# Row-maximum scores of an attention kernel in pairs of 64-row tiles, with a new order of loads

**Profiler page.** One profiled execution on the slowest core, in us unless ns is written; L12 is line 12 of the kernel. 1 busy time (PEld: TensorE's weight loads), 2 busy tenths in 40 slices (PEclk: granted clock), 3 DMA queues, 4 the chain that ended last, 5 costly groups with the idle time before them and its releaser, 6 DMA issues.

```text
span 1025.9 us, 12926 instructions
## 1 busy us (share of the span) xinstructions
PE 782.8 (76%) x3564; PEld 331.8 (32%) x3564; DVE 749.7 (73%) x1205; ACT 471.1 (46%) x546; POOL 323.2 (32%) x383
## 2 busy tenths in 40 slices
PE   5668999999999999796947994490776666678572
PEld 3212232233232323234635773230222222224221
DVE  3766888888888888655501121778999999998758
ACT  2335767677667676472412231485333323331442
POOL 3213400001100000000671453106977777660000
PEclk9567999999999999895878998695898999899776
DMA  4451111111111111212013342102553444420131
GB/s 132 137 193 30 35 33 32 31 29 29 31 30 35 31 33 29 64 38 60 29 52 83 97 123 75 36 13 95 185 183 127 171 133 164 143 102 1 42 80 43
DMA packets 50470, 77.19 MB, mean 75 GB/s; under 512 B 10420, under 2 KB 29287, under 8 KB 50439
## 3 DMA queue, kind: packets, MB, share of 16 engines
q1 hardware_dynamic: 45826, 70.93, 22.3%
q0 software_dynamic: 2304, 4.74, 1.4%
q10 hardware_dynamic: 2308, 1.15, 0.4%
HBM read 57.29 MB, written 16.16 MB: 72 GB/s over the span
## 4 chain that ended last, share of the span: by engine, by line
PE 35%; DVE 24%; DMA 15%; issue 14%; POOL 4%; SPq 3%; ACT 3%; DVEq 0%; ACTq 0%; POOLq 0%
DMA arena<-arena 12%; PE pair L1452 7%; PE pair L1363 7%; DVE arena L1233 7%; PE pair L1373 7%; DVE arena L1227 5%; PE pair L1544 4%; PE pair L1555 4%; POOL slot_x_d L612 3%; DVE arena L972 3%; SPq L393 1%; DVE xnum L278 1%; PE pair L1702 1%; DVE ln_stats L266 1%; PE pair L1604 1%
## 5 line engine op out<-in xcount | busy, mean ns | idle before, releaser
L972 DVE TENSOR_REDUCE arena<-pair 128x1 f32<-128x512 f32 x512 | 320.5, 683 | 68.4 <-PE pair L1363 67.8
L714 ACT ACTIVATE arena<-pair 128x1024 f32<-128x1024 f32 x256 | 248.3, 1021 | 157.6 <-PE pair L1373 157.6
L1373 PE MATMUL pair<-arena 99*128 99x512 bf16 x512 | 195.2, 389 | 30.3 <-DMA arena<-arena 30.0
L1363 PE MATMUL pair<-arena 96*128 96x512 bf16 x512 | 204.3, 402 | 6.8 <-DMA arena<-k_parts_d 5.2
L674 POOL TENSOR_TENSOR arena<-arena 128x1024 f32<-128x1024 f32 x64 | 150.0, 2354 | 50.9 <-DVE arena L1227 49.5
L1227 DVE TENSOR_TENSOR_SCAN arena<-pair,arena 128x1024 f32<-128x1024 f32 x64 | 145.6, 2276 | 2.7 <-POOL arena L674 2.7
L868 ACT ACTIVATE pair<-arena,alog 128x1024 f32<-128x1024 f32 x64 | 71.5, 1118 | 149.2 <-DVE arena L1227 149.1
L1452 PE MATMUL pair<-arena 128*32 128x512 f32 x1024 | 138.1, 612 | 0.6 <-ACT arena L714 0.6
L1662 PE MATMUL pair<-arena,ident 128*128 128x512 f32 x256 | 128.7, 627 | 11.7 <-DVE arena L1239 11.7
L519 POOL TENSOR_TENSOR arena<-arena 128x8 bf16<-128x8 f32 x32 | 6.4, 201 | 336.5 <-DVE arena L977 336.5
L1363 PEld LDWEIGHTS pair<-arena 96*128 96x128 bf16 x512 | 50.4, 99 | 160.4 <-DVE arena L972 108.6
(11 more groups left out here) (256 smaller groups left out, 810.2 us busy)
## 6 DMA issues: line engine op xcount, KB each, us to landing
arena<-b_rows_d SPq DMA_DIRECT2D x64, 512.0 KB, 3.7
arena<-q_parts_d SPq DMA_DIRECT2D x32, 144.0 KB
arena<-k_parts_d SPq DMA_DIRECT2D x32, 144.0 KB
arena<-in_L_ffn_w SPq DMA_DIRECT2D x16, 256.0 KB, 3.0
arena<-xT SPq DMA_DIRECT2D x48, 64.0 KB, 2.0
slot_x_d<-zero SPq DMA_DIRECT2D x4, 645.0 KB, 5.1
arena<-slot_x_d SPq DMA_DIRECT2D x8, 322.5 KB, 3.6
head_out_d<-arena SPq DMA_DIRECT2D x126, 18.0 KB
```

The costliest lines, as they stand in the source:

```text
L714: sc.activation(probs[:, kt % NPROB, :], st_pair[kt % 2][:, :], ACT.Exp, scale=SCALE)\
L972: v.reduce_max(mx[:, mslot, n // 2, n % 2:n % 2 + 1], ring_bank[k % 3], AX).then_inc(s_("ring_read"), 1)
L1363: t.matmul(ring_bank[k % 3], qbuf[0:96, slot, (n // 2) * P:(n // 2 + 1) * P], kbuf[0:96, slot, (n % 2) * CH:(n % 2 + 1) * CH], start=True, ...
L1373: return t.matmul(st_pair[kt % 2][:, h * CH:(h + 1) * CH], kbuf[0:99, slot, kt * P:(kt + 1) * P], qbuf[0:99, slot, h * CH:(h + 1) * CH], s ...
```

**Starting point.**

| | us |
|---|---|
| median of 3 runs | 1026.84 (1024.73 to 1027.51) |
| the profiled execution | 1027.66 |
| its span, first to last instruction | 1025.9 |
| TensorE busy (matmuls) | 782.8 |
| VectorE busy | 749.7 |
| ScalarE busy | 471.1 |
| GpSimd busy | 323.2 |

**Reference program.**

```
q = split_heads(holo_linear(x, basis_q, phase_q, amp_q))
k = split_heads(holo_linear(x, basis_k, phase_k, amp_k))
v = split_heads(holo_linear(x, basis_v, phase_v, amp_v))
attn = jnp.einsum('bhqd,bhkd->bhqk', q, k) * scale
attn = jax.nn.softmax(attn, axis=-1)
out = jnp.einsum('bhqk,bhkd->bhqd', attn, v)
```

**Change tried.**

- Row-maximum scores: product over 64 of the 72 rows (the product of both third parts is left out of the row maximum; the scores that are exponentiated keep all 72), the first half of the keys in array rows 0 to 63 from `qbuf` and `kbuf`, the second half in rows 64 to 127 from new buffers `q2` and `k2`. The two matmuls of a query tile are issued back to back (`s_pair`) and wait together for two banks. On TensorE a pair stands ahead of an even key tile's two matmuls and behind an odd one's.
- `load_unit` has six DMAs for two. GpSimd loads `q2` and `k2` with four DMAs per unit (`load_twin`), for units 0 to 3 at the start and for unit u + 4 behind the split of the maximum in unit u.
- SyncE's unit: loads, the head stores of unit u - 1, then the maximum of unit u + 1. The 22 weight loads stand ahead of `store_parts(0)`. The eight zero-row stores are issued by ScalarE behind its copies of V.
- The unit loops of TensorE and VectorE are written out in full; SyncE's first four units are.

```diff
+TOP = 8 * HD
+UNIT_LOADED, TWIN_LOADED = 6 * 16, 4 * 16
+ALL_UNITS = UNITS // 4 * UNIT_LOADED
...
+        q2 = ar(4 * L // 2).bitcast(BF16).rearrange("p (s n) -> p s n", s=4)
+        k2 = ar(4 * CH // 2).bitcast(BF16).rearrange("p (s n) -> p s n", s=4)
...
-            def load_unit(u, slot):
-
-                for buf, parts, ap in ((qbuf, q_parts_d, [[L, 3 * HD], [0, 3], [1, L]]),
-                                       (kbuf, k_parts_d, [[0, 3], [L, 3 * HD], [1, L]])):
-                    sp.dma_start(buf[0:ROWS, slot, :], bass.AP(tensor=parts.tensor, offset=u * HD * 3 * L, ap=ap))\
-                        .then_inc(s_(f"unit_loaded{slot}"), 16)
...
-            sp.wait_ge(s_("constants_ready"), 1)
-            for k in range(4):
-                sp.dma_start(slot_x_d[k * (SLOTS // 4):(k + 1) * (SLOTS // 4), :].rearrange("(p r) c -> p (r c)", p=P),
-                             zero[:, :]).then_inc(s_("rows_zeroed"), 16)
-            for k in range(4):
-                sp.dma_start(picked_d[k * (NTOK // 2):(k + 1) * (NTOK // 2), :].rearrange("(p r) c -> p (r c)", p=P),
-                             zero[:, 0:NTOK // 2 // P * C]).then_inc(s_("rows_zeroed"), 16)
...
                 sp.dma_start(dst, src).then_inc(s_("net_loaded"), 16)
...
+            store_parts(0)
+            sp.wait_ge(s_("parts_stored0"), 4 * 16)
+            sp.wait_ge(s_("qk_cleared"), 1)
+            def load_unit(u, slot):
+                for dst, parts, at, ap in (
+                        (qbuf[0:48, slot, :], q_parts_d, 0, [[L, 2 * HD], [0, 3], [1, L]]),
+                        (kbuf[0:48, slot, :], k_parts_d, 0, [[0, 2], [L, 3 * HD], [1, L]]),
+                        (qbuf[48:TOP, slot, :], q_parts_d, 2 * HD * L, [[L, HD], [0, 2], [1, L]]),
+                        (kbuf[48:TOP, slot, :], k_parts_d, 0, [[3 * L, HD], [L, 2], [1, L]]),
+                        (qbuf[TOP:ROWS, slot, :], q_parts_d, 2 * HD * L, [[L, HD], [1, L]]),
+                        (kbuf[TOP:ROWS, slot, :], k_parts_d, 2 * L, [[3 * L, HD], [1, L]])):
+                    sp.dma_start(dst, bass.AP(tensor=parts.tensor, offset=u * HD * 3 * L + at, ap=ap))\
+                        .then_inc(s_(f"loaded{slot}"), 16)
...
+            for u in range(3):
+                load_unit(u, u)
+            store_parts(1)
+            load_max(MAXT_READ, 0, 0)
             sp.wait_ge(s_("parts_stored1"), 4 * 16)
-            def unit(i, s, last):
+            def unit(i, s, last, first=False):
                 u = 4 * i + s
                 if not (last and s > 0):
                     sp.wait_ge(s_("st_done"), KT * u + 1)
                     load_unit(u + 3, (s + 3) % 4)
+                if not (first and s == 0):
+                    store_head(u - 1, (s - 1) % 2)
                 if not (last and s == 3):
                     load_max(LAST_READ if last and s == 2 else MAXT_READ + ITEMS * (u + 1), (s + 1) % 4, (s + 1) % 2)
-                store_head(u, s % 2, range(1) if last and s == 3 else range(2))
+                else:
+                    store_head(u, s % 2, range(1))
                 if last and s == 1:
...
+            def load_twin(u, slot):
+                for dst, parts, at, ap in (
+                        (q2[TOP:TOP + 48, slot, :], q_parts_d, 0, [[L, 2 * HD], [0, 3], [1, L]]),
+                        (k2[TOP:TOP + 48, slot, :], k_parts_d, CH, [[0, 2], [L, 3 * HD], [1, CH]]),
+                        (q2[TOP + 48:P, slot, :], q_parts_d, 2 * HD * L, [[L, HD], [0, 2], [1, L]]),
+                        (k2[TOP + 48:P, slot, :], k_parts_d, CH, [[3 * L, HD], [L, 2], [1, CH]])):
+                    pool.dma_start(dst, bass.AP(tensor=parts.tensor, offset=u * HD * 3 * L + at, ap=ap))\
+                        .then_inc(s_(f"twin_loaded{slot}"), 16)
...
+            pool.wait_ge(s_("parts_stored0"), 4 * 16)
+            for u in range(2):
+                load_twin(u, u)
             pool.wait_ge(s_("v_copied"), 4)
             stage_v(0, 0).then_inc(s_("v_staged"), 1)
...
+            for u in range(2, 4):
+                load_twin(u, u)
             ch.mark(g.memset(ones_b[:], 1.0))
             ch.mark(g.memset(zero[:], 0.0))
...
                     split_max(u + 2, s % 2, c or At(base + 4 * u))
-
+                if not last:
+                    load_twin(u + 4, s)
+            pool.wait_ge(s_("parts_stored1"), 4 * 16)
             for s in range(4):
                 unit(0, s, False, ch)
...
+            act.wait_ge(s_("constants_ready"), 1)
+            for k in range(4):
+                act.dma_start(slot_x_d[k * (SLOTS // 4):(k + 1) * (SLOTS // 4), :].rearrange("(p r) c -> p (r c)", p=P),
+                             zero[:, :]).then_inc(s_("rows_zeroed"), 16)
+            for k in range(4):
+                act.dma_start(picked_d[k * (NTOK // 2):(k + 1) * (NTOK // 2), :].rearrange("(p r) c -> p (r c)", p=P),
+                             zero[:, 0:NTOK // 2 // P * C]).then_inc(s_("rows_zeroed"), 16)
...
-            with dve.Fori(0, UNITS // 4 - 1) as i:
+            for i in range(UNITS // 4):
                 for s in range(4):
-                    unit(i, s, False)
-            for s in range(4):
-                unit(UNITS // 4 - 1, s, True)
+                    unit(i, s, i == UNITS // 4 - 1)
...
+            def ring_wait(item):
+                if item >= 3:
+                    pe.wait_ge(s_("ring_read"), item - 2)
+            def s_pair(slot, qt, item):
+                ring_wait(item + 1)
+                t.matmul(ring_bank[item % 3], qbuf[0:TOP, slot, qt * P:(qt + 1) * P], kbuf[0:TOP, slot, 0:CH],
+                         start=True, stop=True).then_inc(s_("ring_full"), 1)
+                t.matmul(ring_bank[(item + 1) % 3], q2[TOP:P, slot, qt * P:(qt + 1) * P], k2[TOP:P, slot, :],
+                         start=True, stop=True).then_inc(s_("ring_full"), 1)
+            def max_T(m, mslot, item):
                 pe.wait_ge(s_("max_split"), m + 1)
-                ring_wait(item0, k)
-                t.matmul(ring_bank[k % 3][0:24, 0:P], mparts[:, mslot, :], ident_b[:], start=True, stop=True)\
+                ring_wait(item)
+                t.matmul(ring_bank[item % 3][0:24, 0:P], mparts[:, mslot, :], ident_b[:], start=True, stop=True)\
                     .then_inc(s_("ring_full"), 1)
...
+            def score_pass(v, slot, item, maxT_slot):
+                pe.wait_ge(s_(f"loaded{slot}"), UNIT_LOADED)
+                pe.wait_ge(s_(f"twin_loaded{slot}"), TWIN_LOADED)
+                for qt in range(KT):
+                    if 2 * qt == T_AT and maxT_slot is not None:
+                        max_T(v - 1, maxT_slot, item)
+                        item += 1
+                    s_pair(slot, qt, item)
+                    item += 2
...
-                item0 = 33 + ITEMS * u
+                item = 33 + ITEMS * u
                 v_slot, u1_slot = (s + 2) % 4, (s + 1) % 4
                 scores = not (last and s >= 2)
                 if scores:
-                    pe.wait_ge(s_(f"unit_loaded{v_slot}"), 32 * (i + (1 if s < 2 else 2)))
-                k = 0
+                    pe.wait_ge(s_(f"loaded{v_slot}"), UNIT_LOADED * (i + (1 if s < 2 else 2)))
+                    pe.wait_ge(s_(f"twin_loaded{v_slot}"), TWIN_LOADED * (i + (1 if s < 2 else 2)))
                 for j in range(KT):
-                    for h in range(2):
-                        n = 2 * j + h
-                        if n == T_AT and not (last and s == 3):
-                            max_T(u + 1, (s + 1) % 2, item0, k)
-                            k += 1
-                        if scores:
-                            s_half(v_slot, n, item0, k)
-                            k += 1
-                        if last and s == 3 and j >= KT - 2:
-                            continue
-
-                        if h == 0:
-                            if j == KT - 2:
-                                pe.wait_ge(s_(f"max_loaded{u1_slot}"), 16 * (i + (1 if s < 3 else 2)) + 16)
-                            pe.wait_ge(s_("exp_done"), KT * u + j + 1)
-                        ins = st_half(s if j < KT - 2 else u1_slot, (j + 2) % KT, h)
-                        if h == 1:
-                            ins.then_inc(s_("st_done"), 1)
+                    if 2 * j == T_AT and not (last and s == 3):
+                        if not scores:
+                            pe.wait_ge(s_("ring_read"), item)
+                        max_T(u + 1, (s + 1) % 2, item)
+                        item += 1
+                    if scores and j % 2 == 0:
+                        s_pair(v_slot, j, item)
+                        item += 2
+                    if not (last and s == 3 and j >= KT - 2):
+                        if j == KT - 2:
+                            pe.wait_ge(s_(f"max_loaded{u1_slot}"), 16 * (i + (1 if s < 3 else 2)) + 16)
+                        pe.wait_ge(s_("exp_done"), KT * u + j + 1)
+                        for h in range(2):
```

(56 more changed lines are left out.)

35 lines of the change are left out of this document (1 added, 34 removed).

**Outcome.** The edit saved 4.7% of the run time.

| | before | after |
|---|---|---|
| median of runs on one chip | 1027.17 us (4 runs, 1024.73 to 1032.3) | 979.38 us (4 runs, 979.2 to 980.15) |
| profiled execution (its span) | 1027.66 us (1025.9) | 980.15 us (978.5) |
| pass 0 begins, pass 1 ends | 37.70, 58.62 | 39.97, 63.42 |
| passes 3 to 29, one unit | 12.03 | 10.98 |
| pass 31 ends, rest of the span | 443.57, 582.3 | 394.97, 583.5 |

The ratio is 0.953 (95% interval 0.9493 to 0.9567). 975 was predicted, 952 to 1010 as the range. The numbers of the last three lines come from the timelines.

What follows compares the result with a forecast made beforehand. TensorE was taken to set the pace, VectorE close behind. End of pass 31: 58.62 + 5.6 + 0.9 + 30 x 10.9 = 392.1 against 443.57, -51.5, so about 975 us; range 952 to 1010.

Steps and rivals of the forecast that it cites:

- Reading of the profile before: Steady attention stretch: 12.03 us a unit, TensorE setting the pace; 24 us above 30 such units put down to two stalls.
- SyncE's order: Head stores before the maximum's load: new order removes 0.48 us a unit and the 5.97 us stall near the last units.
- Start of the queue: Zero-row stores and 22 weight loads on SyncE held unit 0 back, a 12.47 us stall; moving them costs 0 to 0.5.
- Pairs at 0.22, borders at 0.09: TensorE: a pair takes 0.22 us, saving 1.76 a unit; each new tile-shape border costs 0.09; floor 10.5 a unit.
- The ring without reserve: Three score banks, two per pair: VectorE's 0.2 and 0.3 us beyond reading add to TensorE's pace, 10.9 a unit.
- Drain: TensorE: the skill says changing tiling mode drains the engine; forecast 0.09 us per border, a full drain priced at 0.16.
- rival D: TensorE: every border costs a matmul's whole tail, 0.16 us; 11.7 a unit, total 999 us; chance 0.12.
- Twin loads: GpSimd: 1.26 us each, 5.0 a unit, covered; 16 at the start delay the first split, a 2.1 us stall.
- Rival E: GpSimd's queue makes it slower: decides from 2.5 us a twin load; at 2.8, total 1069 us; chance 0.06.
- Start: Passes 0 and 1: 1.0 us later begin, 2.5 for pairs at half clock, 2.1 stall; together 5.6 (0 to 9).
- First unit: Unit after pass 1: 0.9 us extra for running at half clock.
- Zero rows beside unit 0's loads: Start: zero rows on ScalarE's queue share DMA engines and may slow unit 0's maximum, total 0 to 2 us later.

Runs made afterwards that it cites:

- e10: The kernel before with SyncE's new order, early weight loads and zero rows on ScalarE, but no pairs or twin loads: 993.85 us, 11.57 a unit.
- e3: The changed kernel with SyncE's unit order of before (loads, maximum, then the unit's own head stores): 1014.92 us, 12.05 a unit.
- e4: The changed kernel with zero rows and the 22 weight loads back on SyncE behind the first maximum's load: 989.34 us, first unit 24.50.
- e1: The changed kernel with both score matmuls of a pair in array rows 0 to 63, so they can't run side by side: 1042.2 us, 12.37 a unit.
- e2: The changed kernel with both matmuls of a pair reading 96 rows of the unit's own tiles: 995.07 us, 11.57 a unit.
- e8: The changed kernel with VectorE reading only the first 256 of each half's 512 scores for the row maximum: 962.81 us, 10.48 a unit.
- e14: The changed kernel with the pair between the turned maximum's tile's two transposed matmuls and each half waiting for its own bank: 972.0 us, ratio 0.946.
- e13: The changed kernel with SyncE's loads of units 1 and 2 and twin loads of units 1 to 3 waiting until pass 0 begins: 980.48 us.
- e9: The changed kernel with every twin load on GpSimd issued twice, the second into rows nobody reads: 993.56 us.
- e11: The changed kernel with the pair behind the turned maximum placed between that tile's two transposed matmuls: 977.0 us, 10.86 a unit.
- e12: The changed kernel with the pair behind the turned maximum placed behind both transposed matmuls of that tile: 979.12 us, 10.95 a unit.
- e5: The changed kernel with each matmul of a pair waiting only for its own bank: 979.23 us, 10.97 a unit.

**Why the prediction was right, point by point.**

- **Reading of the profile before**: the 24 us above 30 even units were put down to two stalls, but the two waits are 12.47 + 5.97 = 18.4. The units behind the stalls were long too (13.81 and 13.57), with TensorE at the lower clock. The sum does not use the 24, so nothing came of it.
- **SyncE's order**: the 0.48 us a unit and the 5.97 stall are gone as forecast, the maximum 2.8 us into the unit. Shown by e10 without pairs (11.57 for 12.03) and by e3, where the waits come back. The six loads took 4.1 us of SyncE and not 3.3, under cover.
- **Start of the queue**: the 12.47 us stall is gone; undone (e4) it returns as 9.06 us of wait, and the first unit is 11.2 longer.
- **Pairs at 0.22, borders at 0.09**: halves 0.00 to 0.01 apart; eight pairs save 1.68 for 1.76; borders 0.10 by e1 against e2. TensorE's floor 10.5 was 10.48 (e8).
- **The ring without reserve**, + 0.2 + 0.3 and a few hundredths: + 0.50 (e8). That the ring costs half a microsecond was right; how it is made up was luck. The 0.3 at the pass end costs TensorE 0.06, and the copy of the maximum, put at 0.2, costs 0.44, since VectorE idles 0.30 behind it for the next pair. The sum of 10.9 also left out the turned maximum's 0.15 that the floor of 10.5 holds: 10.48 + 0.50 is the 10.975 measured. The miss is 2.2 us over 30 units. The half microsecond isn't a law, as e14 shows: 10.76.
- **Drain**: the Trainium skill (TensorEngine Tiling (Array Packing), Key Properties) says that changing the tiling mode drains the engine. The runs agree that a change of tile shape costs something, but 0.10 us (e1 against e2) and not the 0.16 by which I had priced rival D.
- **Twin loads**: mis-sized. Taken at 1.26, they took 0.54 to 0.77 (medians 0.557 and 0.637); of the 2.1 us stall 0.2 is there (the wait of L1401 for GpSimd). Rival E needed 2.5 and more.
- **Start**: pass 0 began 2.27 later, not 1.0, a term that no row had given. Without twins and four of the six loads it begins 37.08 (e10). In the runs with the changed kernel's start it begins 39.01 to 39.97, so these loads cost 1.9 to 2.9, of which 0.3 to 1.3 is the next units' loads (e13). The pairs at half clock cost 2.5 as forecast: from pass 0's begin to pass 1's end 23.45 against 20.92. Together + 4.8 against 5.6; that it is so near is luck, since the late begin makes up for the stall that did not come.
- **First unit**: + 2.3 (13.27 - 10.975) against 0.9. The granted clock stayed 0.50 until 68.2, so 4.8 us of this unit ran at the lower level; half of that, 2.4, is the loss (an estimate from these two times). The clock rose at 63 to 70 in all runs of the experiments but e1. Where TensorE waited for no DMA behind pass 1, the first unit took 12.5 to 13.3 (e2, e3, e9, e11, e12); it took 14.6 to 15.9 where it waited 0.4 to 3.6 us for unit 0's maximum (e10, e13, e5, e14, e8).
- Sum at the end of pass 31: 394.97 against 392.1: + 2.2 for the unit, + 1.4 for the first unit, - 0.8 for the start, so the near total is in part two misses that cancel. Behind it the span was 1.2 longer where 0.5 less was forecast; the same later stages take 581.5 to 584.0 in the runs here, so that isn't the change's.
- **Zero rows beside unit 0's loads**: the Trainium skill (DMA: Bandwidth & Descriptors, Issuing engines are not separate DMA queues) says that DMAs of all issuing engines share the same sixteen engines and interleave. The trace agrees so far that a zero-row store on ScalarE's queue took 8.7 us to land, where it took 5.1 on SyncE's, and the DMA engines were 0.83 busy from 40 to 63. Unit 0's maximum was not waited for, so 0 of the 0 to 2 us came. That was cover: it was issued at 54.67 and wanted only at 62.00. Where pass 1 ended sooner or the zero rows went later (e5, e8, e13, e14), TensorE waited 1.5 to 3.6 us, and the maximum came 7.6 to 9.7 us after its issue, against 2.04 in a steady unit of e3. What share of that is the zero rows', and what the second batch's stores', no run tells apart.

**To carry to other kernels.**

A faster engine gains only what its queue's neighbours let it: here reordering one DMA queue and its start was worth 32 to 34 us without the pairs, and with the old order the pairs, with the loads that they need, were worth nothing. Price a denser use of the array with its borders and with the buffers that must be free at once; eight pairs kept a third of what they saved. Where one wait is left in a period, put work that is already there into it, and let each half wait for what it alone needs.

**What the runs showed of the hardware.**

- Two 64-row matmuls of 512 columns in the two halves of the array start within 0.01 us and each takes its usual 0.39; in one half they follow 0.22 to 0.23 apart (e1). A border between 64-row tiles and 99-row ones costs 0.10 at a granted clock of 1.00 (e1 against e2).
- A plain DMA from GpSimd occupied it 0.54 to 0.77 us, whether 16 or 48 rows, with one pause of 2.79 us in the changed kernel and two of 2.45 in e9.
- After TensorE had waited 2.5 us in a steady stretch, the granted clock was 0.50 for a few us (e9). In e1 it stayed 0.50 to 115 us with TensorE busy all the time from 63 on; one execution, its cause open.
- A small load that landed in 2.04 us in a steady unit (e3) took 7.6 to 9.7 us at the start (e5, e8, e13, e14), with the DMA engines busy about 1.0 of the time from 50 to 60 (e5).
